# Five engines' instruction orders of stage one drawn up anew in a two-stage transformer kernel

**Profile.** The page is one execution under the profiler, slowest core; times in us unless marked ns, Lnnn a source line. Parts: engine busy times, 40 slices in busy tenths (PEclk is TensorE's granted clock), DMA queues, the critical chain, the costliest instruction groups (busy, mean ns, idle before and its releaser), DMA issues. The chain is left out here.

```text
span 496.1 us, 6939 instructions; the slowest of 8 cores (489.8 to 496.1 us)
## 1 busy us (share of the span) xinstructions
PE 370.8 (75%) x2032; PEld 163.2 (33%) x2032; DVE 409.0 (82%) x954; ACT 319.0 (64%) x808; POOL 170.9 (34%) x256
## 2 busy tenths in 40 slices
PE   3658878597899988899887888835585903698666
PEld 1312213121354444442221222123263502266345
DVE  5998999969988659838989998866998599868892
ACT  4559999879568543789979989943334611545341
POOL 5243001120034411541011020033464796645571
PEclk9888999879999999999989999995858565599895
DMA  4555400024300351045005300000200000000001
GB/s 115 121 162 155 151 1 1 1 54 120 104 3 2 88 147 46 29 96 157 0 1 153 124 1 1 2 0 16 49 2 1 0 0 0 1 2 0 1 1 43
DMA packets 18176, 24.20 MB, mean 49 GB/s; under 512 B 3767, under 2 KB 15418, under 8 KB 17274
## 3 DMA queue, kind: packets, MB, share of 16 engines
q1 hardware_dynamic: 18138, 23.76, 17.0%
HBM read 16.74 MB, written 6.82 MB: 47 GB/s over the span
## 5 line engine op out<-in xcount | busy, mean ns | idle before, releaser
L614 ACT ACTIVATE exps<-ring,f_negmax 128x512 f32<-128x512 f32 x256 | 172.7, 773 | 20.7 <-DVE f_negmax L810 19.4
L810 DVE TENSOR_REDUCE f_negmax<-ring 128x1 f32<-128x512 f32 x256 | 157.0, 676 | 18.3 <-PE ring L1006 18.1
L1006 PE MATMUL ring<-qs,ks 125*128 125x512 bf16 x256 | 85.6, 402 | 30.9 <-ACT exps L614 26.0
L614 ACT ACTIVATION_READ_ACCUMULATOR exps<-ring,f_negmax 128x1 f32 x256 | 74.9, 292 | 0.0
L1017 PE MATMUL f_av<-exps,f_vs 128*32 128x512 f32 x512 | 69.9, 644 | 5.8 <-POOL f_vs L535 5.7
L1006 PEld LDWEIGHTS ring<-qs,ks 125*128 125x128 bf16 x256 | 21.9, 98 | 110.8 <-ACT exps L614 92.6
L535 POOL TENSOR_TENSOR f_vs<-f_v,f_inv 128x64 f32<-128x64 f32 x32 | 9.4, 294 | 137.8 <-DVE f_inv L817 137.8
L896 DVE TENSOR_REDUCE a_mx<-ring 128x1 f32<-128x384 f32 (+3 forms) x88 | 49.9, 629 | 5.9 <-PE ring L1035 5.7
L1033 PE MATMUL ring<-ks,qs 125*128 125x128 bf16 (+3 forms) x128 | 28.3, 301 | 3.2 <-DMA qs<-scratch_q 1.5
L2055 PE MATMUL s_down<-wdT,s_hqT 128*128 128x128 f32 (+1 forms) x96 | 20.1, 374 | 5.4 <-ACT s_hqT L1717 5.4
L1017 PEld LDWEIGHTS f_av<-exps,f_vs 128*32 128x32 f32 x512 | 12.5, 113 | 32.2 <-issue 19.5
(11 more groups left out here) (250 smaller groups left out, 740.8 us busy)
## 6 DMA issues: line engine op xcount, KB each, us to landing
ks<-scratch_k SPq DMA_DIRECT2D x36, 96.0 KB
qs<-scratch_q SPq DMA_DIRECT2D x36, 96.0 KB
ks<-scratch_k SPq DMA_DIRECT2D x18, 192.0 KB
qs<-scratch_q SPq DMA_DIRECT2D x18, 192.0 KB
scratch_q<-parts_q SPq DMA_DIRECT2D x6, 384.0 KB, 3.9
scratch_k<-parts_k SPq DMA_DIRECT2D x6, 384.0 KB, 4.4
scratch_q<-parts_q SPq DMA_DIRECT2D x6, 256.0 KB, 4.6
x<-in_L_attn_x SPq DMA_DIRECT2D x2, 256.0 KB, 3.6
```

What stands on the lines that cost most here:

```text
L614: act.activation(pt[q % NBUF][:, j, i * SEQ:(i + 1) * SEQ], bank("f_scores", n, r), ACT.Exp, bias=f_negmax[:, r % 16:r % 16 + 1], accum_ou ...
L810: dve.tensor_reduce(f_negmax[:, r % 16:r % 16 + 1], bank("f_scores", n, r), AX.X, ALU.max, negate=True).then_inc(f_max_done, 1)
L1006: pe.matmul(dst, ks[b][0:MROW, h, kb * P:(kb + 1) * P], qs[b][0:MROW, h, :], start=True, stop=True).then_inc(f_sc_pe, 1)
```

**Starting point.**

| | us |
|---|---|
| median of 3 timed runs | 498.85 |
| lowest and highest | 498.67, 500.26 |
| span of the profiled execution, slowest of 8 cores | 496.1 |
| spans of the 8 cores | 489.8 to 496.1 |
| VectorE busy | 409.0 (82%) |
| TensorE busy | 370.8 (75%) |
| ScalarE busy | 319.0 (64%) |
| GpSimd busy | 170.9 (34%) |

**Computes.**

```python
x = L0_attn_x                                     # (16, 512, 128)
x = x + 0.5 * L0_ffn(layernorm(x))                # stage one
x = x + L0_attn(layernorm(x))                     # stage one, causal, 16 heads of 8
x = x + 0.5 * L0_ffn(layernorm(x))                # stage one
x = x + 0.5 * L1_ffn(layernorm(x))                # stage two, fp4 feed-forward
x = x + L1_attn(layernorm(x))                     # stage two, linear attention
x = x + 0.5 * L1_ffn(layernorm(x))                # stage two

def L0_ffn(x):
    q, k, v = split_heads(x @ Wq), split_heads(x @ Wk), split_heads(x @ Wv)
    attn = softmax(k @ q.T / sqrt(128), axis=-1)  # rows are keys, over the queries
    z = l2_normalize(merge_heads(attn.T @ v) @ Wo)
    return gelu(l2_normalize(z @ Wff))
```

**Modification.** The strings that give each engine its order in stage one are replaced. Every step is still there once on its engine, and no step's code is changed (gelu:0 is written gelu:0.0, which is the same step). Stage two's orders stay. As TensorE's order sets which step takes which bank of the ring, the banks move too. The diff, cut to the beginning of each list and to a part of TensorE's list in the attention block:

```diff
 STAGE1_SP = """
-    f_spill:0.0-1 f_stack:0.0-2 f_spill:1.0-1 minus:0 f_stack:1.0-2 a_spill:0.0-1 a_stack:0.0-2 rows:0.0-2
+    f_spill:0.0-1 f_stack:0.0-2 minus:0 f_spill:1.0-1 f_stack:1.0-2 a_spill:0.0-1 a_stack:0.0-2 rows:0.0-2
 """
 STAGE1_POOL = """
-    zeros:0 scale:0 scale:1 constants:0 split_q:0 split_k:0 split_q:1 split_k:1 pad:1.0 values:0.0 pad:1.1
-    values:0.1-7 values:1.0 z1:0 values:1.1 z2:0 scale:2 values:1.2 split_q:2 values:1.3 split_k:2 values:1.4-6
...
+    zeros:0 scale:0 scale:1 split_q:0 split_k:0 pad:1.0-1 split_q:1 split_k:1 values:0.0 constants:0 values:0.1-7
+    values:1.0 z1:0 z2:0 values:1.1-2 scale:2 values:1.3 split_q:2 split_k:2 values:1.4-7 max:0.0 z1:1 max:0.1 z2:1
...
 """
 STAGE1_ACT = """
-    pad:0.0 xT:0 f_q:0 f_k:0 f_v:0 xT:1 pad:0.1 f_q:1 f_k:1 f_v:1 f_exps:0.0-63 f_exps:1.0-4 f_u:0 f_exps:1.5-15 zT:0
-    f_exps:1.16-19 gelu:0 f_exps:1.20-27 xT:2 f_exps:1.28-29 a_q:0 f_exps:1.30 a_k:0 f_exps:1.31-63 mT:0.0 f_u:1
...
+    xT:0 f_q:0 f_k:0 pad:0.0-1 xT:1 f_v:0 f_v:1 f_q:1 f_k:1 f_exps:0.0-63 f_exps:1.0-3 f_u:0 f_exps:1.4-8 zT:0
+    f_exps:1.9-23 gelu:0.0 f_exps:1.24-31 xT:2 f_exps:1.32-35 a_q:0 f_exps:1.36-38 a_k:0 f_exps:1.39-63 f_u:1 mT:0.0
...
 """
 STAGE1_DVE = """
-    f_stats:0.0 f_apply:0 f_stats:1.0 w4_quantise:0.0-3 f_q:0 f_k:0 f_apply:1 w4_quantise:0.4-9 a_weights:0 f_q:1
-    f_k:1 w4_copy:0.0 f_max:0.0-10 f_invert:0.0 f_max:0.11-17 f_invert:0.1 f_max:0.18-25 f_invert:0.2 f_max:0.26-34
-    f_invert:0.3 f_max:0.35-41 f_invert:0.4 f_max:0.42-49 f_invert:0.5 f_max:0.50-58 f_invert:0.6 f_max:0.59-63
...
+    f_stats:0.0 f_apply:0 f_stats:1.0 f_q:0 w4_quantise:0.0-1 f_k:0 w4_quantise:0.2-4 f_apply:1 w4_quantise:0.5-9
+    f_k:1 f_q:1 w4_copy:0.0 f_max:0.0-10 f_invert:0.0 f_max:0.11-20 f_invert:0.1 f_max:0.21-29 f_invert:0.2
+    f_max:0.30-37 f_invert:0.3 f_max:0.38-46 f_invert:0.4 f_max:0.47-49 a_weights:0 f_max:0.50-54 f_invert:0.5
+    f_max:0.55-57 f_invert:0.6 f_max:0.58-63 f_max:1.0-2 f_invert:0.7 f_max:1.3-8 wo:0 f_max:1.9-11 f_invert:1.0
...
 """
 STAGE1_PE = """
-    f_xT:0 f_q:0 f_k:0 f_v:0 a_weights:0 f_xT:1 f_q:1 f_k:1 f_v:1 w4:0.0-2 f_scores:0.0-14 f_av:0.0-1 f_scores:0.15-21
...
-    mT:0.1 a_max:0.22 a_scores:0.7-9 a_max:0.23-28 a_v:0 a_scores:0.10-13 a_av:0.0 a_scores:0.14-15 a_av:0.1
-    a_scores:0.16-18 a_av:0.2 a_scores:0.19 a_max:0.29-30 a_av:0.3 a_xT:1 a_max:0.31-33 a_q:1 a_max:0.34-35 mT:0.2
-    a_k:1 a_max:0.36 a_av:0.4 a_max:0.37-41 a_av:0.5 a_scores:0.20-23 a_av:0.6 a_scores:0.24 a_av:0.7 a_max:0.42-43
-    a_scores:0.25-27 a_av:0.8 a_scores:0.28-29 mT:0.3 uT:0.0-1 a_v:1 a_av:0.9-11 a_scores:0.30-31 uT:0.2
-    a_scores:0.32-39 a_av:0.12 a_max:1.0-7 a_av:0.13 a_max:1.8-12 a_av:0.14 a_max:1.13-14 a_av:0.15 a_max:1.15-17
...
+    f_xT:0 f_q:0 f_v:0 f_k:0 f_xT:1 f_q:1 f_v:1 f_k:1 w4:0.0-2 f_scores:0.0-14 f_av:0.0-1 f_scores:0.15-22 f_av:0.2
+    f_scores:0.23-26 f_av:0.3 f_scores:0.27-32 f_av:0.4-5 f_scores:0.33-39 f_av:0.6 f_scores:0.40-42 f_av:0.7
+    f_scores:0.43-49 f_av:0.8 a_weights:0 f_scores:0.50 f_av:0.9 f_scores:0.51-56 f_av:0.10-11 f_scores:0.57-60
+    f_av:0.12-13 f_scores:0.61-63 f_scores:1.0-6 f_av:0.14-15 f_scores:1.7-8 wo:0 zT:0 f_scores:1.9-15 f_av:1.0
...
+    a_scores:0.8-12 a_max:0.31 a_v:0 a_scores:0.13-17 a_max:0.32-34 a_xT:1 a_max:0.35-37 a_q:1 mT:0.2 a_max:0.38-39
+    a_av:0.0 a_max:0.40-41 a_k:1 a_scores:0.18 a_max:0.42 a_av:0.1-3 a_scores:0.19-20 a_max:0.43 a_scores:0.21-24
+    a_v:1 mT:0.3 a_scores:0.25-28 a_av:0.4-6 a_scores:0.29 a_av:0.7-8 uT:0.0-1 a_scores:0.30-34 a_av:0.9-11
+    a_scores:0.35 uT:0.2 a_scores:0.36 a_max:1.0-3 a_scores:0.37-38 a_av:0.12 a_max:1.4-8 a_av:0.13 a_max:1.9
+    a_scores:0.39 a_max:1.10-14 a_av:0.14-15 a_max:1.15 uT:0.3 mT:1.0 a_max:1.16-20 cT:0 a_max:1.21-23 a_scores:1.0
...
 """
```

More of the change, by code:

```diff
@@ L82 @@
 STAGE1_POOL = """
-    zeros:0 scale:0 scale:1 constants:0 split_q:0 split_k:0 split_q:1 split_k:1 pad:1.0 values:0.0 pad:1.1
-    values:0.1-7 values:1.0 z1:0 values:1.1 z2:0 scale:2 values:1.2 split_q:2 values:1.3 split_k:2 values:1.4-6
-    max:0.0 values:1.7 z1:1 max:0.1 causal:0.0 z2:1 causal:0.1-2 scale:3 causal:0.3-5 max:0.2 split_q:3 split_k:3
-    causal:0.6 max:0.3 causal:0.7-11 max:1.0-1 causal:1.0 scale:4 causal:1.1-2 max:1.2 split_q:4 split_k:4
-    causal:1.3-5 max:1.3 causal:1.6-11 values:2.0-2 scale:5 values:2.3 split_q:5 split_k:5 values:2.4-7 values:3.0
@@ L88 @@
-    z1:2 values:3.1 z2:2 values:3.2-7 q_scale:0 z1:3 divide_x:0 z2:3 scale_x:0
+    zeros:0 scale:0 scale:1 split_q:0 split_k:0 pad:1.0-1 split_q:1 split_k:1 values:0.0 constants:0 values:0.1-7
+    values:1.0 z1:0 z2:0 values:1.1-2 scale:2 values:1.3 split_q:2 split_k:2 values:1.4-7 max:0.0 z1:1 max:0.1 z2:1
+    causal:0.0 scale:3 max:0.2 causal:0.1-2 split_q:3 split_k:3 max:0.3 causal:0.3-11 max:1.0-1 causal:1.0 scale:4
+    causal:1.1 max:1.2 causal:1.2-3 split_q:4 causal:1.4-5 split_k:4 max:1.3 causal:1.6-11 values:2.0-1 scale:5
@@ L89 @@
+    values:2.2-3 split_q:5 split_k:5 values:2.4-7 values:3.0-3 z1:2 values:3.4-5 z2:2 values:3.6-7 q_scale:0 z1:3
+    divide_x:0 z2:3 scale_x:0
 """
 STAGE1_ACT = """
-    pad:0.0 xT:0 f_q:0 f_k:0 f_v:0 xT:1 pad:0.1 f_q:1 f_k:1 f_v:1 f_exps:0.0-63 f_exps:1.0-4 f_u:0 f_exps:1.5-15 zT:0
-    f_exps:1.16-19 gelu:0 f_exps:1.20-27 xT:2 f_exps:1.28-29 a_q:0 f_exps:1.30 a_k:0 f_exps:1.31-63 mT:0.0 f_u:1
-    a_exps:0.0-2 zT:1 a_exps:0.3-5 mT:0.1 a_exps:0.6-9 gelu:1 a_exps:0.10-19 xT:3 a_u:0.0 a_q:1 mT:0.2 a_k:1
@@ new lines @@
+    f_exps:1.9-23 gelu:0.0 f_exps:1.24-31 xT:2 f_exps:1.32-35 a_q:0 f_exps:1.36-38 a_k:0 f_exps:1.39-63 f_u:1 mT:0.0
+    zT:1 a_exps:0.0-4 mT:0.1 a_exps:0.5-7 gelu:1.0 a_exps:0.8-17 xT:3 a_q:1 mT:0.2 a_k:1 a_exps:0.18-19 a_u:0.0
+    a_exps:0.20-24 mT:0.3 a_u:0.1 a_exps:0.25-31 a_u:0.2 a_exps:0.32-39 a_u:0.3 mT:1.0 cT:0 a_exps:1.0-1 mT:1.1
+    a_exps:1.2-15 xT:4 f_q:2 mT:1.2 f_k:2 a_exps:1.16-19 a_u:1.0 a_exps:1.20-24 mT:1.3 a_exps:1.25-27 f_v:2 a_u:1.1
+    a_exps:1.28-34 a_u:1.2 a_exps:1.35-39 f_exps:2.0-3 a_u:1.3 f_exps:2.4-14 cT:1 f_exps:2.15-35 xT:5 f_exps:2.36-37
@@ L99 @@
+    f_q:3 f_exps:2.38-39 f_k:3 f_exps:2.40-42 f_v:3 f_exps:2.43-63 f_exps:3.0-7 f_u:2 f_exps:3.8-21 zT:2
+    f_exps:3.22-63 gelu:2.0 f_u:3 zT:3 gelu:3.0 q_xT:0
 """
 STAGE1_DVE = """
-    f_stats:0.0 f_apply:0 f_stats:1.0 w4_quantise:0.0-3 f_q:0 f_k:0 f_apply:1 w4_quantise:0.4-9 a_weights:0 f_q:1
-    f_k:1 w4_copy:0.0 f_max:0.0-10 f_invert:0.0 f_max:0.11-17 f_invert:0.1 f_max:0.18-25 f_invert:0.2 f_max:0.26-34
-    f_invert:0.3 f_max:0.35-41 f_invert:0.4 f_max:0.42-49 f_invert:0.5 f_max:0.50-58 f_invert:0.6 f_max:0.59-63
@@ L104 @@
[L104 to L113, removed]
@@ L114 @@
-    f_invert:3.1 ff:2 f_max:3.18-26 f_invert:3.2 f_max:3.27-33 f_invert:3.3 f_max:3.34-42 f_invert:3.4 f_max:3.43-50
-    f_invert:3.5 f_max:3.51-58 f_invert:3.6 f_max:3.59-63 f_invert:3.7 f_x:2.0 q_stats:0 wo:3 q_apply:0 scales_x:0
-    ff:3 round_x:0 f_x:3.0
+    f_stats:0.0 f_apply:0 f_stats:1.0 f_q:0 w4_quantise:0.0-1 f_k:0 w4_quantise:0.2-4 f_apply:1 w4_quantise:0.5-9
+    f_k:1 f_q:1 w4_copy:0.0 f_max:0.0-10 f_invert:0.0 f_max:0.11-20 f_invert:0.1 f_max:0.21-29 f_invert:0.2
+    f_max:0.30-37 f_invert:0.3 f_max:0.38-46 f_invert:0.4 f_max:0.47-49 a_weights:0 f_max:0.50-54 f_invert:0.5
@@ new lines @@
+    f_max:0.55-57 f_invert:0.6 f_max:0.58-63 f_max:1.0-2 f_invert:0.7 f_max:1.3-8 wo:0 f_max:1.9-11 f_invert:1.0
+    f_max:1.12-22 ff:0 f_max:1.23-24 f_invert:1.1 f_max:1.25-28 f_x:0.0 f_invert:1.2 a_stats:0.0 f_max:1.29-30
+    a_apply:0 f_max:1.31-36 f_invert:1.3 f_max:1.37-39 a_q:0 f_max:1.40-42 a_k:0 f_invert:1.4 f_max:1.43-52
+    f_invert:1.5 f_max:1.53-63 f_invert:1.6 a_max:0.0-3 f_invert:1.7 a_max:0.4-16 wo:1 a_max:0.17-21 ff:1
+    a_max:0.22-29 f_x:1.0 a_max:0.30 a_stats:1.0 a_max:0.31 a_v:0 a_apply:1 a_max:0.32-37 a_q:1 a_max:0.38-41 a_k:1
@@ new lines @@
+    a_max:0.42-43 a_v:1 a_u:0.0-2 a_max:1.0-13 a_u:0.3 a_max:1.14-24 a_x:0 a_max:1.25 f_stats:2.0 a_max:1.26-30
+    f_apply:2 a_max:1.31-36 f_q:2 a_max:1.37-38 f_k:2 a_max:1.39-43 a_u:1.0-2 f_max:2.0-10 f_invert:2.0
+    f_max:2.11-12 a_u:1.3 f_max:2.13-19 f_invert:2.1 a_x:1 f_max:2.20-29 f_invert:2.2 f_stats:3.0 f_max:2.30-33
+    f_apply:3 f_max:2.34-35 f_invert:2.3 f_max:2.36-40 f_q:3 f_max:2.41-42 f_k:3 f_max:2.43 f_invert:2.4
+    f_max:2.44-50 f_invert:2.5 f_max:2.51-59 f_invert:2.6 f_max:2.60-63 f_max:3.0-3 f_invert:2.7 f_max:3.4-11
@@ L117 @@
+    f_invert:3.0 f_max:3.12-22 f_invert:3.1 wo:2 f_max:3.23-25 f_invert:3.2 f_max:3.26-34 f_invert:3.3 f_max:3.35-43
+    f_invert:3.4 f_max:3.44-51 f_invert:3.5 f_max:3.52-56 ff:2 f_max:3.57-63 f_invert:3.6-7 f_x:2.0 q_stats:0 wo:3
+    q_apply:0 scales_x:0 ff:3 round_x:0 f_x:3.0
 """
 STAGE1_PE = """
-    f_xT:0 f_q:0 f_k:0 f_v:0 a_weights:0 f_xT:1 f_q:1 f_k:1 f_v:1 w4:0.0-2 f_scores:0.0-14 f_av:0.0-1 f_scores:0.15-21
-    f_av:0.2-3 f_scores:0.22-30 f_av:0.4-5 f_scores:0.31-38 f_av:0.6-7 f_scores:0.39-45 f_av:0.8-9 f_scores:0.46-54
@@ L121 @@
[L121 to L125, removed]
@@ L126 @@
```

(31 more changed lines are left out.)

**Forecast.** No single engine bounds throughout: serial preparation, then ScalarE in the first feed-forward block; TensorE is busy 26.01 of 30 us in attention. 498.85 + 2.0 (beginning) - 0.2 (interleaving) = 500.6 us, 8 in 10 between 494.0 and 505.0.

**Outcome.** Change in run time: +3.6%.

The changed kernel took 516.76 us (516.20 to 517.07, four runs) against 498.76 us, a ratio of 1.0361 (95% interval 1.0342 to 1.0379). The span of the profiled execution grew from 496.1 to 514.5 us. All of it is stage one: its last GELU starts at 355.77 us instead of 336.06, and what follows is 1.3 us shorter than before.

The account below looks back on a forecast made before the run.

Parts of the forecast that it names:

- That nothing bounds the beginning but a serial chain, and ScalarE the first pass: Until 30.04 us, serial preparation on ScalarE, TensorE and VectorE; then ScalarE bounds the first feed-forward block, busy 30.00 of 30 us.
- That ScalarE's two clears hold the second xnT, to 22.6 us, and the first maximum, to 32.0: Preparation: two 3.6 us clears ahead of batch 1's xnT end it at 22.6, not 19.06; first maximum 2 us later.
- the priced chain: Preparation: f_k copy at 14.8, clears to 22.0, xnT 22.6, f_k copied 27.9, first maximum 32.0 against 30.04 us.
- That the first pass keeps its length, and a_weights goes into VectorE's slack: First feed-forward block: ScalarE stays full, absorbing no delay; a_weights copies fit VectorE's about 2 us to spare in 30.
- That the interleaving behind the first pass comes to -0.2 us: Attention and layer changes: interleaving can win or lose, set at minus 0.2 us net.
- That the stack's transfers start at about the same time: The stack's transfers wait for the clears in either order, so their start hardly moves; no separate time was priced.
- The way to the other side, TensorE's idle time in attention: Attention, 90 us: TensorE's roughly 4 us idle per 30 closes by half, 6 us, giving 494.9 us; chance of faster 0.36.

**Why the prediction was wrong.**

The forecast was 500.6 us, slower by about 2; it is slower by 18.0. The main cause is that the new lists spoil the first feed-forward pass and the preparation ahead of it: with those alone put back as they were, the excess over the kernel before falls from 3.61% to 1.14%, by 12.3 us. Two moves make about half of the whole: GpSimd's clears of batch 1 laid over VectorE's normalisation (put back alone, the time fell from 516.8 to 511.9 us), and reciprocals placed late in VectorE's list (22 of them moved ahead alone: 511.4 us; both together: 507.8 us; by the ratios on one chip 1.74 of the 3.61 points).

**That nothing bounds the beginning but a serial chain, and ScalarE the first pass.** Right for the kernel before. It should have raised the question what could break ScalarE's full load: in the changed kernel it was busy 25.08 us of the 30 from 50 to 80 us instead of 30.00.

**That ScalarE's two clears hold the second xnT, to 22.6 us, and the first maximum, to 32.0.** This step failed. The clears ran where the forecast put them, to 22.18 us, but xnT ended at 26.95 us and the first maximum came at 35.97. The forecast read ScalarE's list and passed over GpSimd's, in the same diff, where two clears of 3.51 us had moved ahead of the second split. They covered VectorE's four TENSOR_SCALARs, which took 6.44 us. With GpSimd's clears alone put back these took 1.10 us, xnT ended at 22.28 us and the first maximum came at 31.44. So the priced chain was sound and had left out its longest link. Behind xnT the terms held: 5.5 us to the end of f_k's copy for 5.3, and 3.6 to the first maximum for 4.0. That one engine's clears lock the other out agrees with the Trainium skill, page "SBUF — State Buffer", section "Who interferes with whom", which says that VectorE in a two-port mode, which a tensor_scalar can enter, and GpSimd take a shared pair of ports by turns, and that whoever "issues first gets the shared pair for the whole instruction". By the same section of the Trainium skill a tensor_reduce doesn't contend: in the kernel before, a 3.51 us clear on GpSimd fell on the first maxima, and eleven of them took 6.67 us, 0.61 each, against 6.66 us in the changed kernel with no clear beside them; the trace agrees.

**That the first pass keeps its length, and a_weights goes into VectorE's slack.** This failed too, by 7.4 us (50.9 us instead of 43.5), in large part through the late reciprocals: each holds a value product, and the scores behind it in TensorE's list come late. The forecast took an average of busy time for slack. The ring has six banks and the lists are strict, so a step is late or not against its neighbours, not against a 30 us mean. With 22 reciprocals ahead the pass took 47.2 us, and with the clears put back as well 44.5 in the median of the eight cores (51.2 in the changed kernel, 43.6 before). The other way round, five of them moved late in the kernel before stretched it from 43.5 to 62.4 us and the kernel to 513.4 us. The a_weights step costs the pass about 0.5 us, not nothing: at full clock the eighth of the pass around it took 6.3 us with it and 5.8 with it moved back. With clears and reciprocals put back, the slowest core lost 1.6 us more there at a granted clock of 0.58; seven cores did not, and their passes took 44.5 to 44.7 us with a_weights in the middle.

**That the interleaving behind the first pass comes to -0.2 us.** Mis-sized: by the traces it adds 6.4 us up to the last GELU, less 1.3 us in stage two; with only the first pass and its preparation undone, 1.14% (5.7 us) stayed. From exponential 48 of the second pass to the start of the third block the delay fell from 16.2 to 14.6 us on the slowest cores, but by only 0.3 us in the median of the eight cores, so attention gained little. The second pass added about 3 us, and the end of the third block 3.7 us: between the last exponential's start and the last copy of f_u lie 6.2 us instead of 3.6, where the last two reciprocals stand behind maximum 63 and 32 value products run after it, in 5.98 us at a granted clock of 0.60. In the kernel before 16 ran there, in 1.92 us at 1.00. With 22 reciprocals moved, the first of these two ahead of the last six maxima, the 6.2 us became 3.5 on four of the cores, as fast as before; on the other four, the slowest among them, the last 16 value products took 3.4 to 3.6 us and the stretch 4.9 to 5.2, so that the end gave back only 0.6 of its 3.7 us. So the order and the lower clock hold the end together; what makes the second pass longer isn't settled.

**That the stack's transfers start at about the same time.** Right: 22.28 us against 22.66.

**The way to the other side, TensorE's idle time in attention.** There was less to win than the forecast took: the 4 us idle of 30 were those of one window, and over the 90 us ahead of the third block TensorE idled 7.5 us in the kernel before, not 12, and 7.1 us (of 89.5) in the changed one. From 170 to 200 us it was busy 28.36 us instead of 26.01, but there the changed kernel is some 15 us behind and at other work. And the loss had been made before attention.

**What to carry to other kernels.**

When the orders of several engines change at once, read each list against the others: for every small step that releases something (here a reciprocal of 0.19 us), count how many steps its consumer's engine can take before it stops for it. Slack read from a window's busy share is no sure room for a step in a strict list with a short ring of buffers: 2 us were free in 30, and a step of four copies of 0.28 us each still cost the pass 0.5. Before a loss in one core's trace is put down to the order, look at the same place on the other cores: here one core of eight lost 2.6 us at a step that cost the others 1.0. Keep bulk clears on GpSimd away from the short elementwise work of VectorE that a chain hangs on, even when neither engine looks busy.

**What the hardware showed unexpectedly.**

Four TENSOR_SCALARs on 128x128 f32 took 1.10 us undisturbed, 1.94 us in the kernel before beside a GpSimd TENSOR_TENSOR (15.93 to 17.12 us), and 6.44 us beside two GpSimd MEMSETs of 3.51 us.

A stall on TensorE can cost more than its own length. Sixteen value products take 1.92 us at a granted clock of 1.00; in the kernel before with five reciprocals made late they took 3.16 us and 3.64 us, behind stalls of 2.12 and 2.20 us, while the clock granted was 0.59 (55.3 to 58.5 us) and 0.50 (63.8 to 67.6 us). In the changed kernel the clock granted from 50 to 80 us was 0.89, in the kernel before 1.00, and between 50 and 55 us it was 0.66, a mixture of the two levels, 1.2 and 2.4 GHz.

But the stall alone does not decide it. In the changed kernel with 22 reciprocals moved ahead, TensorE idled 2.37 to 2.39 us on every core ahead of the last sixteen value products of stage one; four cores then took 1.92 or 1.93 us for them, four 3.4 to 3.6. And with clears and reciprocals both put back, the slowest core's clock fell to 0.61 (63.6 to 68 us) with no stall above 0.37 us in the 3.6 us before, in which TensorE was busy 2.38 us; core 0, busy the same 2.38 us before the same step, kept 1.00. What decides between them is not shown.

A transfer issued early can land at different times: TensorE's a_weights step, with the same lists ahead of it, ran at 15.84 us in the kernel before and at 18.15 us in the profile of the changed kernel whose lists up to the end of the first pass were those of before; there TensorE waited 4.12 us for the DMA of a_wo_raw. Its first exponential was 1.6 us late for it. The cores of one execution differ as much: in the kernel before the step ran between 15.65 and 18.01 us, on every core behind that DMA.
